# A second branch prefetch hint in TensorE's four-tile code

**Profiler page.** The page is one execution under the profiler, slowest core; times in us unless marked ns, Lnnn a source line. Parts: engine busy times, 40 slices in busy tenths (PEclk is TensorE's granted clock), DMA queues, the critical chain, the costliest instruction groups (busy, mean ns, idle before and its releaser), DMA issues.

```text
span 1128.7 us, 16930 instructions
## 1 busy us (share of the span) xinstructions
PE 1066.4 (94%) x5984; PEld 937.3 (83%) x5985; DVE 499.8 (44%) x742; ACT 398.6 (35%) x635; POOL 280.2 (25%) x198
## 2 busy tenths in 40 slices
PE   4936999999999999899999999999999999999995
PEld 4925999988888888799898999989898888888884
DVE  4094453533553354444353453534525344443452
ACT  4321433344234333342324433344323433253233
POOL 1003321133213321313123321133202331234113
PEclk9997999999999999999999999999999999999998
DMA  7724223454317422733415423454034544354415
GB/s 279 257 98 141 87 91 112 131 104 159 98 54 199 152 59 80 204 77 112 122 64 147 107 91 111 130 102 158 19 111 130 103 159 131 101 123 158 128 56 109
DMA packets 97664, 136.99 MB, mean 121 GB/s; under 512 B 5840, under 2 KB 66256, under 8 KB 97552
## 3 DMA queue, kind: packets, MB, share of 16 engines
q1 hardware_dynamic: 86240, 106.20, 28.3%
q0 software_dynamic: 11376, 30.15, 12.8%
HBM read 117.98 MB, written 22.54 MB: 125 GB/s over the span
## 4 chain that ended last, share of the span: by engine, by line
PE 91%; issue 6%; DMA 1%; ACT 1%; DVE 0%; POOL 0%; SPq 0%; ACTq 0%; POOLq 0%; DVEq 0%
PE up_ps L1005 57%; PE out_ps L1024 31%; PE up_ps L940 2%; DMA xs<-in_L_attn_x_dram 1%; PE out_ps L958 1%; ACT xn L572 0%; DMA x_rows<-xn_rows,gather_ids 0%; POOL x_rows L488 0%; DMA xn_rows<-xn 0%; SPq L387 0%; DVE stats L694 0%; POOL gather_ids L482 0%; POOLq L298 0%; DVE xT_lo L868 0%; ACT xT_hi L613 0%
## 5 line engine op out<-in xcount | busy, mean ns | idle before, releaser
L1005 PE MATMUL up_ps<-xT_hi,w_hi 128*128 128x272 f32 (+1 forms) x1344 | 434.0, 323 | 4.9 <-issue 3.4
L1005 PE MATMUL up_ps<-xT_lo,w_hi 128*128 128x272 f32 (+1 forms) x1344 | 434.0, 323 | 0.0
L1005 PE MATMUL up_ps<-xT_hi,w_lo 128*128 128x272 f32 (+1 forms) x1344 | 433.9, 323 | 0.0
L477 POOL TENSOR_TENSOR w_lo<-w_raw,w_hi 128x1024 fp32r<-128x1024 f32 x57 | 151.8, 2663 | 579.4 <-ACT w_hi L607 579.4
L1005 PEld LDWEIGHTS up_ps<-xT_hi,w_hi 128*128 128x128 f32 x1344 | 253.9, 189 | 23.9 <-issue 3.8
L1005 PEld LDWEIGHTS up_ps<-xT_lo,w_hi 128*128 128x128 f32 x1344 | 253.9, 189 | 18.3
L1005 PEld LDWEIGHTS up_ps<-xT_hi,w_lo 128*128 128x128 f32 x1344 | 253.8, 189 | 17.3
L915 DVE TENSOR_TENSOR g<-up_ps,silu 128x272 f32<-128x272 f32 (+1 forms) x168 | 88.0, 524 | 404.1 <-PE up_ps L1005 404.1
L640 ACT ACTIVATE gT_hi<-g 128x272 fp32r<-128x272 f32 (+1 forms) x168 | 83.8, 499 | 351.7 <-DVE g L915 351.7
L1024 PE MATMUL out_ps<-w_hi,gT_hi 128*128 128x512 f32 (+1 forms) x504 | 198.0, 393 | 0.0
L1024 PE MATMUL out_ps<-w_hi,gT_lo 128*128 128x512 f32 (+1 forms) x504 | 196.9, 391 | 0.0
(11 more groups left out here) (130 smaller groups left out, 476.2 us busy)
## 6 DMA issues: line engine op xcount, KB each, us to landing
w_raw<-in_L_ffn_w_dram SPq DMA_DIRECT2D x177, 512.0 KB, 5.7
xs<-in_L_attn_x_dram SPq DMA_DIRECT2D x8, 512.0 KB, 8.8
xn_rows<-xn SPq DMA_DIRECT2D x16, 256.0 KB, 3.2
base_x<-xn_rows SPq DMA_DIRECT2D x16, 256.0 KB, 2.9
out_dram<-base_sum POOLq DMA_DIRECT2D x16, 256.0 KB, 6.0
x_rows<-xn_rows,gather_ids POOLq DMA_INDIRECT x45, 5.4
out_dram<-x_rows,scatter_ids POOLq DMA_INDIRECT x36, 5.3
w_row<-in_L_attn_weight_dram SPq DMA_DIRECT2D x2, 256.0 KB, 3.3
```

Source lines behind the costliest of these rows:

```text
L477: pool.tensor_tensor(w2_lo[W2_BUF[c]][:, :], raw[RAW_BUF[c]][:, W13:W13 + W2E], w2_hi[W2_BUF[c]][:, :].bitcast(F32), ALU.subtract).then_in ...
L1005: last = pe.matmul(bank[:, 0:n], lhs[:, block], rhs[:, k, first:first + n], start=(i == 0), stop=(i == 3 * DC - 1))
```

**Starting point.**

| | us |
|---|---|
| median of three runs | 1131.46 (1130.9 to 1132.72) |
| profiled execution, its own time | 1130.33 |
| span of the profile | 1128.7 |
| TensorE busy | 1066.4 (94%) |
| VectorE busy | 499.8 (44%) |
| ScalarE busy | 398.6 (35%) |
| GpSimd busy | 280.2 (25%) |

**Task.**

```python
x = L0_attn_x                                   # (2, 1024, 512)
xn = _layernorm(x, axis=-1)
# _L0_attn_ref: einsum('bes,st->bet', xn, Wr + Wc) + bias, Wr and Wc upper-triangular decay matrices
# _L0_ffn_ref:
topk_w, topk_idx = jax.lax.top_k(softmax(x_flat @ gate_w), 2)
h = silu(ragged_dot(x_rep_sort, w1, group_sizes)) * ragged_dot(x_rep_sort, w3, group_sizes)
out = ragged_dot(h, w2, group_sizes)            # weighted by topk_w, added per token
return x + _L0_attn_ref(xn, ...) + _L0_ffn_ref(xn, ...)
```

**Change tried.** TensorE's body of code marks a second place, ahead of step 6, and in the four-tile body the branch to the five-tile body gets a hint there. The hint for the repeat stays at step 5. In the five-tile body the second mark is taken too, and no branch uses it. Other engines use `marks[0]` as before.

```diff
                     if hinted:
                         again.branch_hint(marks[0])
+                        if k == 1:
+                            other.branch_hint(marks[1])
                     elif aligned and k == 1:
                         other.branch_hint(marks[0])
...
             def superblock(s, n_tiles, tokens, mark):
                 n_units = len(units_of(0, tokens))
                 for step in range(NCH):
-                    if step == NCH - 2:
+                    if step >= NCH - 2:
                         mark()
```

**Predicted.** TensorE was taken to bound the kernel from first superblock to last. Saving 3.38 us of gap and 1.76 us of busy time, 5.14 us, from 1131.46 gave 1126.3 us; predicted 1126.5 us, range 1125.2 to 1132.0.

**After the run.** The kernel needs nearly the same time, 0.48% less.

The kernel takes 1125.92 us after the change (median of six runs, 1125.01 to 1127.46) against 1131.37 us before (six runs, 1130.9 to 1132.72). The ratio is 0.9952, with a 95% interval of 0.9940 to 0.9964: faster by 5.45 us. The profiled execution took 1126.29 us, with a span of 1124.7 us.

What follows compares the result with a forecast made beforehand.

Steps and rivals of the forecast that it cites:

- The gap is on the path: At the branch back to the five-tile body, 474 us: TensorE's idle time, 3.38 us, comes off the kernel's end.
- A gap costs more than its length: In the five-tile superblock behind the 474 us branch: busy time also 1.76 us longer, so 5.14 us saved in all.
- The repeats stay free: At the four-tile body's two repeats (357.51 and 1000.45 us): code still resident, so no gap and no added time.
- The price of a missed repeat: At each of the two four-tile repeats, should its code be missing: 5.14 us, as the branch at 474 us pays.
- The way to the other side: Second hint displaces the first or resident code; both four-tile repeats pay, 2 x 5.14 us, 1136.6 us; slower given 0.19.
- The price of the hint: In each superblock: the hint itself is one instruction, counted as nothing in time.

**Why the prediction was right.**

**The main cause.** The one branch from TensorE's four-tile body back to its five-tile body, at 474 us, found its code missing before the change; the second hint has the head of that code fetched at 352 us, during the first four-tile superblock. The five-tile superblock behind the branch fell from 140.06 to 134.92 us, and the kernel from 1131.37 to 1125.92 us. With the second hint left in place but naming the repeat, so that the code has the same length, the kernel took 1131.38 us and the gap was back at 2.93 us. So it is the branch that the hint names, and not a shift of the code, that makes the gain.

**The gap is on the path (right).** TensorE was forecast to bound the kernel around the branch, so that its idle time would come off the end whole. It did: of the 5.14 us that the superblock lost in the trace, nothing came back later as a wait. The six runs of each kernel differ by 5.45 us, with an interval of 0.9940 to 0.9964 (4.1 to 6.8 us of 1131.37) that holds 5.14.

**A gap costs more than its length (right).** The forecast added 1.76 us of longer busy time to the 3.38 us of idle. In the kernel before, the granted clock was 1.00 up to the gap, 0.50 (1.2 GHz) for the 2.58 us behind it, 0.80 for two more and 1.00 again from 482 us; after the change it is 1.00 throughout, and the first 192 matmuls take 24.19 us. The Trainium skill ("TensorE: Matmul & The Clock Gate", section "What's actually happening") says that "the default state is throttled, and activity releases the throttle". The trace agrees, with 0.50 behind the idle stretch and 1.00 from 482 us, after matmuls without a pause.

**The repeats stay free (right, and so was the reason).** The prediction feared that the later hint takes the earlier one's place, and expected the repeats of the four-tile body to be free all the same, since their code stays resident. The runs showed both halves. With the two hints of the four-tile body in the other order, the branch back lost its hint (a gap of 2.76 us, 1131.01 us), although the same hint alone at the same early place works (1126.25 us): the later hint does take the earlier one's place. And with the hint for the four-tile repeat left out, and only the one for the branch back in that body, the kernel took 1125.38 us with no gap at the repeat. So in the changed kernel the hint for the repeat has no effect on the time, and nothing was lost with it. The head of the five-tile code did fit beside the four-tile code, as forecast: one packet moved ahead, at 352 us, and the repeat behind it moved none. The Trainium skill ("Runtime: NRT & Kernel Launch", section "Instruction fetch mechanics") says that a taken branch whose target lies outside the fetched window has to wait for a fetch of the target page. The trace agrees at 474 us, with an issue gap of 3.38 us and a packet that begins 0.65 us into it. The same section gives TensorE 128 KiB of instruction memory, refilled in blocks of 16 KiB, and speaks of a window of two such blocks. The trace goes with the first figure: the five-tile body, for which the queue moved eight packets and 0.13 MB, was repeated without a packet while its repeat had a hint, so for this engine the measurement decides against a window of two.

**The price of a missed repeat (wrong, without effect on the time).** The way to the other side counted 5.14 us for each repeat that would miss, 1136.6 us in all. That condition never came about in the four-tile body, and where a repeat was made to miss, in the five-tile body without its hint, it cost 1.20 us: a gap of 0.96 us and 0.24 us of busy time, with the clock staying at 1.00. The step that failed is taking the price of one branch for that of another. Both branches lead to the same five-tile code, yet the stop was 3.38 us when the branch came from the four-tile body and 0.96 us when it came from the five-tile body itself. From the start of a packet on the instruction queue to the next matmul it took 2.7 us in the first case and 2.9 us in the second. But the packet began 0.65 us behind the last matmul in the first, and 1.95 us ahead of its end in the second. So, if these packets hold the missing code, the difference lies in when the fetch began; why it began earlier there stays open.

**The price of the hint (a small miss).** The prediction counted one instruction for each superblock. The profile counts 16934 instructions in place of 16930, four more for eight superblocks: the second mark adds one to the four-tile body alone, and none to the five-tile body, where no branch uses it. It can't be seen in the time.

**What to carry to other kernels.**

When a kernel branches between long bodies of code, look in the chain of waits for "issue" of a few microseconds at the first instruction behind a branch, and at the instruction queue for packets there and none ahead of it. Where the bodies' ends have several taken branches, give the last hint to the one whose target isn't resident: on TensorE here a later hint replaced an earlier one, and the repeat of the four-tile body needed none of its own. That is no reason to leave a body without any hint: the repeats of the five-tile body moved no packet with their hint, and cost 1.20 us each without it. Price a gap on TensorE with the slow start behind it, 5.14 us here for 3.38 us of idle, but take that price from the gap in question.

**What was not expected of the hardware.**

- The fetch doesn't start at the hint. In the changed kernel the first matmul of step 6 of the first four-tile superblock (steps count from 0) starts at 334.19 us, and the packet moved between 352 and 353 us. With the branch back named alone one step earlier (step 5 starts at 318.45 us in that run) the packet moved between 356 and 357 us. With the hint at step 6 again, but without the hint for the four-tile repeat, or without the one of the five-tile body, it moved between 355 and 356 us. In all four it came in the last two to six microseconds of the body, wherever the hint stood.
- One prefetched packet lasts. The first four-tile superblock took the other branch, to the repeat, and the packet that was fetched for the branch back was still there at 474 us, after a whole further superblock of 116.52 us in which the queue moved nothing.
- The slow start doesn't grow with the gap. Gaps of 3.38, 2.93 and 2.76 us were followed by 25.94, 27.11 and 25.99 us for the first 192 matmuls, where 24.19 is the time without a gap: the middle one had the longest slow start. Each is from one trace. The clock's rows of the run with the middle one, where the second hint names the repeat (us, PE busy (x), PEclk, DMA share, GB/s):

```profile
477.36:480.00 2.64, 2.64 (x12) 0.50 1.00 138
480.00:482.00 2.00, 2.00 (x10) 0.50 1.03 126
482.00:484.00 2.00, 2.00 (x13) 0.65 0.98 147
484.00:486.00 2.00, 2.00 (x18) 1.00 0.21 37
```

The clock came back about two microseconds later there than in the kernel before, where it was 0.80 from 480 us and 1.00 from 482 us.
